# Causal self attention: the diagonal mask moves from an added mask matmul to a select on GpSimd after the exponential

## The edit

The mask matmul of the second pass and its constant `maskK` go. Fifteen constant rows are appended to the contracted dimension of both operands: for query block n the key-side row is 1, and the query-side row is -2^99 where the query lies in an earlier block of 16. So keys of a later block of 16 than the query's are masked by the score matmul itself. What is left of the diagonal inside a block is set to zero by an `affine_select` on GpSimd, in place, over the first 128 columns of each head of the exponentials; `pe_attend_v` now waits for it. The reciprocal square roots move from before the loop of 12 units to its fourth unit. The constant rows come by six transfers per layer, issued after the first sequence's stacking.

```diff
             def pe_attend_s(self, q, b, g, kind):
-                q.wait_ge(at("mrow", L, b, 2), *free)
+                q.wait_ge(at("mrow", L, b, 2), at("blocks", L, 2, 1), *free)
                 for i, h in enumerate(hs):
-                    q.e.matmul(PS[bk][:, w * i:w * i + w], ks[0:NB, ...], qs[0:NB, h, 256 - w:256],
-                               start=i == 0, stop=False, skip_group_check=True)
-                ov = PS[bk][:, :].rearrange("p (i n) -> p i n", i=len(hs))
-                q.e.matmul(ov[:, :, 0:128], idb[:, :], bc(maskK[:, :], 1, len(hs)), start=False, stop=True,
-                           skip_group_check=True).then_inc(*up("ps2", L, b, g, kind))
+                    mm = q.e.matmul(PS[bk][:, w * i:w * i + w], ks[0:NC, ...], qs[0:NC, h, 256 - w:256],
+                                    start=i == 0, stop=i == len(hs) - 1, skip_group_check=True)
+                mm.then_inc(*up("ps2", L, b, g, kind))
...
             def pe_attend_v(self, q, b, g):
-                    q.wait_ge(at("exp", L, b, g, i // 2))
+                    q.wait_ge(at("keep", L, b, g, i // 2))
...
-                q.wait_ge(at("exp", L, b, g, 2))
+                q.wait_ge(at("keep", L, b, g, 2))
...
+            def pool_keep(self, q, b, g, kind):
+                hs, w, _ = self.kinds(g, kind)
+                v = self.pt(b, g, kind).rearrange("p (i n) -> p i n", n=w)[:, :, 0:128]
+                q.wait_ge(at("exp", self.L, b, g, kind))
+                q.e.affine_select(out=v, in_=v, pattern=[[0, len(hs)], [1, 128]], compare_op=ALU.is_ge, fill=0.0, base=0,
+                                  channel_multiplier=-1).then_inc(*up("keep", self.L, b, g, kind))
...
             def gpsimd(self, q):
-                        ln_pow(q, s, p)
                     for u in range(12):
+                        if u == 3 and self.next_ln(i):
+                            ln_pow(q, *self.next_ln(i))
+                        if 0 <= i < B:
+                            self.pool_keep(q, i, u // 3, u % 3)
                         self.beside(i, u, kv)
...
+            def sp_blocks(self, q, i):
+                NB, NC, n = self.NB, self.NC, 2048 if self.L == 0 else 512
+                q.e.dma_start(self.qw[i][NB:NC, :], I["c_rows"][15:30, :])...
+                q.e.dma_start(self.kw[i][NB:NC, :], I["c_rows"][30:45, 0:n])...
...
                         self.sp_stack(q, i + 2)
+                    if i == -2:
+                        for n in range(3):
+                            self.sp_blocks(q, n)
```

More of the change, by code:

```diff
@@ L90 @@
     scalar_tensor_tensor = bn_stats = bn_aggr = memset = max = match_replace = copy = activation = same
-    iota = dma_start = indirect_dma_start = then_inc = wait_ge = same
+    iota = affine_select = dma_start = indirect_dma_start = then_inc = wait_ge = same
     def value_load(self, *a, **k):
@@ L170, in decoder @@
         maskQ = sb("maskQ", [128, 128], BF)
-        maskK = sb("maskK", [128, 128], BF)
         aux = sb("aux", [128, 1024])
@@ L353, in __init__ @@
                 self.NB = self.NA + 3
+                self.NC = self.NB + 15
                 self.MT = [2, 2 if L == 0 else 1]
@@ L437, in pe_attend_s @@
             def pe_attend_s(self, q, b, g, kind):
-                L, qs, ks, NB = self.L, self.qs[b % 3], self.ks[b % 3], self.NB
+                L, qs, ks, NC = self.L, self.qs[b % 3], self.ks[b % 3], self.NC
                 bk, free = banks.take(self.r2, ("ps2", L, b, g, kind), [("exp", L, b, g, kind)])
                 hs, w, kt = self.kinds(g, kind)
-                q.wait_ge(at("mrow", L, b, 2), *free)
+                q.wait_ge(at("mrow", L, b, 2), at("blocks", L, 2, 1), *free)
                 for i, h in enumerate(hs):
-                    q.e.matmul(PS[bk][:, w * i:w * i + w], ks[0:NB, h // self.per, 128 * kt:128 * kt + 128], qs[0:NB, h, 256 - w:256],
-                               start=i == 0, stop=False, skip_group_check=True)
-                ov = PS[bk][:, :].rearrange("p (i n) -> p i n", i=len(hs))
-                q.e.matmul(ov[:, :, 0:128], idb[:, :], bc(maskK[:, :], 1, len(hs)), start=False, stop=True,
-                           skip_group_check=True).then_inc(*up("ps2", L, b, g, kind))
+                    mm = q.e.matmul(PS[bk][:, w * i:w * i + w], ks[0:NC, h // self.per, 128 * kt:128 * kt + 128], qs[0:NC, h, 256 - w:256],
+                                    start=i == 0, stop=i == len(hs) - 1, skip_group_check=True)
+                mm.then_inc(*up("ps2", L, b, g, kind))
             def pe_attend_v(self, q, b, g):
@@ L753, in sp_rows @@
                         q.e.dma_start(self.kw[i][96:99, :], I["c_rows"][12:15, 0:512]).then_inc(*landing("rows", 1, i))
+            def sp_blocks(self, q, i):
+                NB, NC, n = self.NB, self.NC, 2048 if self.L == 0 else 512
+                q.e.dma_start(self.qw[i][NB:NC, :], I["c_rows"][15:30, :]).then_inc(*landing("blocks", self.L, i, 0))
+                q.e.dma_start(self.kw[i][NB:NC, :], I["c_rows"][30:45, 0:n]).then_inc(*landing("blocks", self.L, i, 1))
             def sp_stack(self, q, b):
@@ L1833, in vector_program @@
             e.tensor_copy(maskQ[:, :], W[:, 128:256]).then_inc(*q.step())
-            e.tensor_copy(maskK[:, :], W[:, 256:384]).then_inc(*q.step())
-            e.tensor_copy(upb[:, :], W[:, 384:512]).then_inc(*q.step())
+            e.tensor_copy(upb[:, :], W[:, 256:384]).then_inc(*q.step())
             e.memset(oneb[:, :], 1.0).then_inc(*q.step())
@@ L1871, in sync_program @@
             e.dma_start(x[:, 0:2, :], xd[:, 0:2, :]).then_inc(*landing("x", 0))
-            e.dma_start(W[:, 0:512], I["c_sq"]).then_inc(*landing("c", "sq"))
+            e.dma_start(W[:, 0:384], I["c_sq"]).then_inc(*landing("c", "sq"))
             e.dma_start(w_att[0], rows_of("w_att0")).then_inc(*landing("w_att", 0))
@@ L1933, in constants @@
     i = np.arange(128)
-    sq = np.zeros((128, 512), np.float32)
-    sq[:, 384:512] = np.where(i[:, None] < i[None, :], 1.0, 0.0)
+    sq = np.zeros((128, 384), np.float32)
+    sq[:, 256:384] = np.where(i[:, None] < i[None, :], 1.0, 0.0)
     sq[:, 0:128] = np.eye(128)
     sq[:, 128:256] = np.where(i[None, :] > i[:, None], -1e30, 0.0)
-    sq[:, 256:384] = np.where(i[:, None] > i[None, :], -1e30, 0.0)
     def part(v):
@@ L1952, in constants @@
     pos = np.arange(S, dtype=np.float32)
-    rows = np.ones((15, H, S), np.float32)
+    rows = np.ones((45, H, S), np.float32)
     rows[3:6] = pos
@@ L1957, in constants @@
         rows[9 + c] = -part(slopes)[c][:, None]
-    bits = (rows.reshape(15, H * S // 2, 2).view(np.uint32) >> 16).astype(np.uint32)
+    blocks, own = np.arange(1, 16)[:, None, None], (np.arange(S) // 16)[None, None, :]
+    rows[15:30] = np.where(own < blocks, -2.0 ** 99, 0.0)
+    rows[30:45] = np.where(own == blocks, 1.0, 0.0)
+    bits = (rows.reshape(45, H * S // 2, 2).view(np.uint32) >> 16).astype(np.uint32)
     return {"c_sq": sq, "c_rows": (bits[:, :, 0] | (bits[:, :, 1] << 16)).view(np.float32)}
```

## What the kernel has to compute

```python
# layer 0                                   # layer 1 (4 key heads shared by 16 query heads)
scores = q @ k.T / sqrt(16)                 scores = q @ k.T / sqrt(16)
scores += slopes * (key - query)            scores = where(key > query, -inf, scores)
scores += where(key > query, -inf, 0)
attn = softmax(scores)                      attn = softmax(scores)
out  = attn @ v                             out  = attn @ v
```

## Where the time went without the edit

| What | Value |
|---|---|
| Median of three runs | 1489.17 us (1489.09 to 1493.73) |
| The profiled execution | 1484.96 us, span 1483.2 us |
| PE, DVE, ACT, POOL busy | 81%, 59%, 45%, 30% of the span |
| The mask matmuls `ps<-maskK,idb` | 192, the first at 65.9 us, the last at 841.9 us |
| Exponentials L662 from 130 to 230 us (layer 0) | 52, mean 602 ns |
| Exponentials L662 from 700 to 800 us (layer 1) | 51, mean 600 ns |

### One profiled run, no edit

The page is one execution under the profiler, slowest core; times in us unless marked ns, Lnnn a source line. Parts: engine busy times, 40 slices in busy tenths (PEclk is TensorE's granted clock), DMA queues, the critical chain, the costliest instruction groups (busy, mean ns, idle before and its releaser), DMA issues.

```text
span 1483.2 us, 25491 instructions
## 1 busy us (share of the span) xinstructions
PE 1208.2 (81%) x8255; PEld 840.0 (57%) x8255; DVE 870.0 (59%) x2380; ACT 674.2 (45%) x1412; POOL 439.8 (30%) x682
## 2 busy tenths in 40 slices
PE   4689998984799999568888777777877857999992
PEld 3467666773366666335566445555555534888651
DVE  3646654675132222257676588999999842644454
ACT  2245544331211111114444499999999942333210
POOL 1000101344400000142422144566665542000276
PEclk9799999997799999759899878889878758999997
DMA  7764751311111111253442110000000013454344
GB/s 138 167 144 116 154 134 62 125 43 60 62 43 48 45 43 47 91 132 94 101 131 65 44 73 1 13 22 26 30 30 26 22 41 110 142 160 151 118 131 120
DMA packets 83197, 122.58 MB, mean 83 GB/s; under 512 B 13638, under 2 KB 71110, under 8 KB 79567
## 3 DMA queue, kind: packets, MB, share of 16 engines
q1 hardware_dynamic: 73852, 95.78, 24.3%
q0 software_dynamic: 9216, 25.18, 5.5%
HBM read 76.73 MB, written 43.78 MB: 81 GB/s over the span
## 4 chain that ended last, share of the span: by engine, by line
PE 48%; issue 16%; ACT 11%; POOL 9%; DVE 7%; DMA 6%; SPq 3%; POOLq 0%; DVEq 0%; ACTq 0%
PE ps L219 14%; PE ps L1070 14%; PE ps L1087 7%; ACT work L1760 6%; DMA W<-q_parts 3%; POOL xs_scratch L1382 3%; ACT work L1765 2%; PE ps L1055 2%; PE ps L1079 2%; POOL work L1791 2%; PE ps L423 2%; POOL rstd L250 1%; DMA k_parts<-work 1%; PE ps L443 1%; DVE work L559 1%
## 5 line engine op out<-in xcount | busy, mean ns | idle before, releaser
L1070 PE MATMUL ps<-W,work 128*128 x628 | 226.4, 494 | 2.9 <-issue 2.8
L1760 ACT ACTIVATE work<-ps,work 128x512 f32<-128x512 f32 x256 | 213.7, 891 | 9.0 <-POOL work L1791 7.3
L1295 DVE TENSOR_TENSOR work<-work,ps 128x128 f32<-128x128 f32 (+1 forms) x118 | 49.6, 421 | 236.7 <-ACT work L1362 236.7
L1698 DVE TENSOR_REDUCE work<-ps 128x1 f32<-128x512 f32 x256 | 172.7, 679 | 24.8 <-PE ps L1607 24.0
L559 DVE TENSOR_REDUCE work<-ps 128x2 f32<-128x512 f32 (+1 forms) x192 | 128.2, 685 | 85.8 <-PE ps L426 85.3
L662 ACT ACTIVATE work<-ps 128x512 f32<-128x512 f32 x192 | 112.9, 601 | 106.8 <-PE ps L446 102.7
L1070 PEld LDWEIGHTS ps<-W,work 128*128 128x128 f32 x628 | 111.4, 192 | 67.9 <-issue 63.0
L1765 ACT COPY work<-ps 128x1024 bf16<-128x1024 bf16 x128 | 143.2, 1118 | 5.1 <-PE ps L1613 5.1
L250 POOL TENSOR_TENSOR rstd<-ve,half 128x1 f32<-128x1 f32 x96 | 56.3, 591 | 282.6 <-DVE ve L246 280.3
L1791 POOL TENSOR_SCALAR work<-work 128x1 f32<-128x1 f32 x256 | 98.8, 386 | 130.5 <-DVE work L1698 116.0
L1607 PE MATMUL ps<-SM,work 128*128 128x512 bf16 x256 | 116.0, 456 | 25.8 <-ACT work L1760 20.3
(11 more groups left out here) (247 smaller groups left out, 2374.6 us busy)
## 6 DMA issues: line engine op xcount, KB each, us to landing
work<-xs_scratch SPq DMA_DIRECT2D x118, 128.0 KB, 2.1
ys_scratch<-work SPq DMA_DIRECT2D x118, 128.0 KB, 1.9
q_parts<-work SPq DMA_DIRECT2D x48, 128.0 KB
W<-k_parts SPq DMA_DIRECT2D x48, 128.0 KB
W<-q_parts SPq DMA_DIRECT2D x16, 384.0 KB
W<-in_w_in SPq DMA_DIRECT2D x6, 1024.0 KB, 11.1
W<-q_parts SPq DMA_DIRECT2D x16, 256.0 KB
W<-in_w_out SPq DMA_DIRECT2D x1, 4096.0 KB, 20.3
```

The source lines that it names most:

```text
L1070: mm = q.e.matmul(PS[bks[c]][:, 0:N], self.XT[s % 2][:, k, :], w[:, k, bass.ds(regs[s] + 512 * c if c else regs[s], N)], start=k == 0, sto ...
L1698: q.e.tensor_reduce(self.mm[:, h:h + 1], PS[banks.of["c1_s", t, h]][:, :], AX, ALU.max).then_inc(*up("c1_mx", t, h))
L1760: q.e.activation(self.ee[n // 2 % 3][:, 512 * (h % 2):512 * (h % 2) + 512], PS[banks.of["c1_s", t, h]][:, :], ACT.Exp, bias=self.nb[:, h:h ...
```

## Measured

Change in run time: +0.64%.

| | Before | After |
|---|---|---|
| Median | 1486.82 us (14 runs, 1479.76 to 1493.73) | 1496.19 us (14 runs, 1492.61 to 1500.77) |
| Ratio | 1 | 1.0064, 95% interval 1.0047 to 1.0081 |
| Profiled execution | 1484.96 us, span 1483.2 us | 1493.29 us, span 1491.6 us |
| PE, POOL busy | 1208.2 us, 439.8 us | 1197.2 us, 531.0 us |

The kernel became 0.64% slower, 9.4 us by the medians, where 20 us of gain were forecast. TensorE did lose work and GpSimd did get 91 us more of it.

The account below looks back on a forecast made before the run. The prediction took TensorE as the pace in layer 0, and TensorE and VectorE in turn in layer 1. Gains of 15 and 9 us less 4 us for the rows made 20 us: 1469 us, range 1459 to 1486.

Parts of the forecast that it names:

- some 1.9 us of mask matmuls per sequence: TensorE, both layers: eight mask matmuls of 0.12 us and four of 0.24 us per sequence, about 15 us a layer.
- 15 us, lies on the path in layer 0: Layer 0, where TensorE sets the pace: nearly all 15 us of removed mask matmuls counted as gain.
- 9 us in layer 1: Layer 1, where TensorE has some slack: 9 us of the removed 15 us counted as gain.
- the constant rows cost 4 us for both layers: Starts of both layers, where stacking waits for transfers: the added constant rows take 4 us off the gain.
- a select costs 0.3 to 0.75 us for 256 elements and 0.6 to 1.5 us for 512: GpSimd, 12 selects per sequence: at its rates here 5 to 12 us per sequence, against some 23 us available.
- three units hide it: Second pass: values are multiplied three units, nearly 6 us, after the scores, covering one exponential and one select.
- GpSimd therefore stays off the path: GpSimd, both layers: the selects were expected to delay nothing, so no loss was counted for them.
- The way to the other side that was named: GpSimd at about 25 us per sequence, TensorE waiting some 2 us for each of 16: about 1520 us; slower given 0.11.

## Looking back

### Why the prediction was wrong

The main cause, stated outright: the change costs more at two places than it saves, so that 9.4 us were lost where 20 us of gain were forecast. Its constant rows delay the start of layer 0 (the rows alone made the kernel 0.51% slower, interval 0.32 to 0.70, 7.6 us). Its selects, with the square roots moved among them, disturb GpSimd's order in layer 1 (in both layers they made the kernel 0.48% slower, interval 0.24 to 0.72; in layer 0 alone 0.04%, interval -0.17 to 0.25). The removed mask matmuls give back only about 0.35%, 5 us: the kernel with the select added was 0.48% slower, and without its mask matmuls (and with another scale of the exponential) 0.13%. This last figure is rough, from almost nothing to about 10 us. The sum 0.51 + 0.48 - 0.35 gives the measured 0.64%, but as the 0.35 is itself a difference, it confirms one thing only: the rows cost as much on the kernel before as on the changed kernel, where leaving them out brought 0.64% down to 0.13%.

- **That TensorE has some 1.9 us of mask matmuls per sequence** was right: 0.11 us lie between the starts of a mask matmul and the next one, eight of them and four of double size in a sequence.
- **That nearly all of this, 15 us, lies on the path in layer 0, and 9 us in layer 1, was wrong.** Both together gave about 5 us. In layer 0 the seven steps from the first sequence's first exponential to the eighth's took 169.4 us before and 165.8 us after, 3.6 us for seven times 1.9. A TensorE that is busy 49.3 of 50 us was read as the only limit, but VectorE's row maxima (685 ns each, one per unit, two banks) are close behind it where units follow each other at once. At the start of the third sequence three mask matmuls went and the stretch stayed at 2.3 us, as TensorE's wait for VectorE grew from 0.16 to 0.56 us; in all of layer 0 these waits rose from 1.1 to 6.1 us. When the changed kernel took its row maxima over half of the keys, those waits fell to 1.0 us and the wait for the stacked queries rose from 8.8 to 13.7 us instead, so a third limit lies close behind. In layer 1 the same seven steps took 159.5 us before and 161.8 us after: no gain shows. But single traces do not settle 2 or 3 us: with the select in layer 0 alone, layer 1 is the same as before and took 162.7 us.
- **That the constant rows cost 4 us for both layers** had the right place in layer 0 and was too small by half: with the rows alone the kernel lost 7.6 us, and the traces show this loss at the start of layer 0 only. The 4 us had no working behind them; six transfers of 120 KB at the 165 GB/s moved there already make about 4.5 us for layer 0, an estimate. They are issued ahead of the second sequence's writes, and the landing of those writes, for which its reads wait, went from 6.7 to 12.1 us. The Trainium skill, DMA: Bandwidth & Descriptors, section Queues, rings and completion order, says that each DMA engine takes the descriptors of one issuing queue in the order of its ring; the trace agrees, as writes issued after the rows landed 5.4 us later.
- **That a select costs 0.3 to 0.75 us for 256 elements and 0.6 to 1.5 us for 512** was right (412 and 643 ns), and so was that three units hide it, for layer 0. **That GpSimd therefore stays off the path was wrong for layer 1.** The load was counted, 5.9 us of selects in some 24 us, but not the order. Four fetches of expert rows of about 1 us each stand ahead of the selects, the square roots and the quantization behind or between them. With the select added to the kernel before, TensorE waited 1.36 us for the last quantization step in one sequence, where it had not waited, and in all of layer 1 4.3 us against 2.2; with the whole change VectorE's wait for square roots in layer 1 rose from 0.3 to 3.6 us. Selects and moved square roots were not tried apart.
- **The way to the other side that was named**, a select at twice the slower rate, is not what happened: the selects kept to the assumed rates, and what the traces show of their cost are waits that come from the order of GpSimd's work.

The granted clock is a part that the runs bear on without settling it. It has two levels, 2.4 and 1.2 GHz, and a mean between them is a mixture. In the trace before, TensorE stood 2.97 us for row maxima at 703 us, and soon after it a mask matmul of 256 columns held it for 0.22 us instead of 0.11: the lower level. Over the whole program the granted clock was 0.88 in the mean over the runs of each of the three kernels without the mask matmuls, and 0.886 to 0.897 for the kernels that keep them. In the traces, over the seven steps of layer 1, it was 0.89 to 0.91 without the mask matmuls and 0.92 to 0.96 with them; over those of layer 0 it was 0.96 to 0.98 in all. From before to after TensorE's busy time fell by 9.8 us over the seven steps of layer 0, but only by 6.3 us over those of layer 1, though as many matmuls had gone. Two busy times from 775 to 865 us, the second half of layer 1's attention and what follows, first the select added to the kernel before, then the same without the mask matmuls (the change without its rows):

```profile
core 0: us, PE busy (x) PEld busy (x) DVE busy (x) ACT busy (x) POOL busy (x), PEclk, DMA share, GB/s
775.00:865.00 90.00, 68.11 (x667) 44.47 (x668) 58.93 (x155) 43.93 (x84) 43.05 (x84) 0.90 0.24 74
```

```profile
775.00:865.00 90.00, 68.71 (x603) 43.61 (x603) 54.16 (x147) 43.51 (x85) 38.79 (x75) 0.78 0.19 65
```

Here 603 matmuls kept PE busy as long as 667 did, and ScalarE did 85 operations against 84. The Trainium skill, TensorE: Matmul & The Clock Gate, section What's actually happening, says that the clock follows how busy the array has been recently; these traces agree, with 0.78 for 603 matmuls and 0.90 for 667. It fits the small gain in layer 1, but no run held the clock fixed, so how much of the missing gain it explains stays open. Open as well is where all of the select's 0.44% in layer 1 falls: the trace shows it for single waits of 1 to 2 us, not for the whole sum.

### What to carry to other kernels

An engine that is busy all the time need not be the only limit: before counting removed work as gain, compare the pace of the next engine in the same loop and of the round trips behind it. Work that moves to an idle engine is priced by its place in that engine's order, by what stands ahead of it and who waits for what it pushes back, and not by the engine's busy share. Constants belong where their transfer meets no one: 0.7 MB issued ahead of writes that the pipeline's start waits for cost 7.6 us here, more than the about 5 us that the removed matmuls gave back.

### What was not expected of the hardware

- The constant rows cost the same 0.51% on the kernel before and on the changed kernel, although in the second the matmuls and waits behind them differ.
- Halving the columns of a row maximum, with a stride of two in PSUM, took a reduction from 685 to 418 ns and the kernel before from 1487.23 to 1475.35 us: 11.9 us, more than the about 5 us that the removal of the mask matmuls gave.
- A select of 512 elements takes 643 ns against 412 ns for 256: about 0.9 ns for each further element and some 180 ns fixed, worked out from these two.
